# First attention of a transformer kernel: a new order of projections, placing, weighings and denominators on the engines, and the second norm's statistics in two pieces

### What is the reference?

```python
x = L0_attn_x                                      # (32, 256, 128) f32
x = x + _L0_attn_ref(_layernorm(x, axis=-1), L0_attn_W_qkv, L0_attn_W_out)
x = x + _L0_ffn_ref(_layernorm(x, axis=-1), ...)   # two layers

def _L0_attn_ref(x, W_qkv, W_out):                 # 16 heads of 8
    qkv = jnp.einsum('bti,oi->bto', x, W_qkv)
    q, k, v = jnp.split(qkv.reshape(B, T, 48, 8).transpose(0, 2, 1, 3), 3, axis=1)
    q, k = _apply_rope(q, cos_sin), _apply_rope(k, cos_sin)
    scores = jnp.einsum('bhqd,bhkd->bhqk', q, k) / np.sqrt(8)
    scores = jnp.where(causal[None, None], scores, -jnp.inf)
    attn = jax.nn.softmax(scores, axis=-1)
    o = jnp.einsum('bhqk,bhkd->bhqd', attn, v)
    return jnp.einsum('bti,oi->bto', o.transpose(0, 2, 1, 3).reshape(B, T, 128), W_out)
```

### What was edited?

No instruction is added or removed. On TensorE `transpose_x` moves from slot 2 to 1, `project_swapped` from 7 to 3 and ahead of `project_qk`, which moves from 4 to 5; `transpose_max` from 4 to 3; the second placing from 9 to 11; the third weighing from 5 to 6, the fourth from 10 to 8 (both now ahead of the spreading of that slot). On VectorE the second `align_den` moves from 11 to 9 and the second `normalize` from 12, ahead of that slot's maximum, to 11; `set_max` from 4 to 3; the second `add_max` from 9 to 11; the two rotations change their order. The second norm's `bn_stats` move from 10 to 8 and its `bn_aggr` to 14. ScalarE copies the transposed input in slot 1 (before: 3), inverts the second denominator in slot 9 (before: 11), and fills the last slots in 9 (before: 8), behind those two.

```diff
--- before.py
+++ after.py
@@ -346,7 +346,6 @@
                 last.then_inc(xT_mm, 1)
 
             def project_qk(s, par):
-                pe.wait_ge(xT_set, count(s, 1))
                 if live(s - 1):
                     pe.wait_ge(slots_set, 2 * count(s - 1, 4, 2))
                 for i in range(2):
@@ -354,7 +353,7 @@
                 last.then_inc(qk_mm, 1)
 
             def project_swapped(s, par):
-
+                pe.wait_ge(xT_set, count(s, 1))
                 for i in range(2):
                     last = nc.tensor.matmul(bank_7[:, i * T:(i + 1) * T], w_qk[:, 2 + i, :], xT[par][:], start=True, stop=True)
                 last.then_inc(swap_mm, 1)
@@ -504,30 +503,34 @@
                 for k in range(16):
                     if k % 2 == 0:
                         scores(p, k, par)
-                    if k == 4 and live(p - 1):
-                        transpose_max(p - 1)
+                    if k == 6 and live(p - 2):
+                        weigh(p - 2, 2, par)
+                    if k == 8 and live(p - 2):
+                        weigh(p - 2, 3, par)
                     if live(p):
                         if k in (0, 2, 8):
                             spread(p, {0: 1, 2: 2, 8: 3}[k])
                         if k == 11:
                             project_v(p, par)
+                    if k == 0 and live(p - 2):
+                        weigh(p - 2, 1, par)
+                    if live(p + 1):
+                        if k == 1:
+                            transpose_x(p + 1)
+                        if k == 3:
+                            project_swapped(p + 1, 1 - par)
                     if live(p - 1):
-                        if k in (5, 9):
-                            place_max(p - 1, k // 9, 1 - par)
+                        if k == 3:
+                            transpose_max(p - 1)
+                        if k in (5, 11):
+                            place_max(p - 1, k // 11, 1 - par)
                         if k == 13:
                             weigh(p - 1, 0, 1 - par)
-                    if live(p - 2):
-                        if k in (0, 5, 10):
-                            weigh(p - 2, {0: 1, 5: 2, 10: 3}[k], par)
-                        if k in (14, 15):
-                            project_out(p - 2, k - 14)
+                    if live(p - 2) and k in (14, 15):
+                        project_out(p - 2, k - 14)
                     if live(p + 1):
-                        if k == 2:
-                            transpose_x(p + 1)
-                        if k == 4:
+                        if k == 5:
                             project_qk(p + 1, 1 - par)
-                        if k == 7:
-                            project_swapped(p + 1, 1 - par)
                         if k == 12:
                             spread(p + 1, 0)
 
@@ -538,13 +541,15 @@
             dve.wait_ge(const_in, 16 * N_CONST)
             nc.vector.tensor_copy(sel[:].rearrange("p a b c n -> p (a b c n)"), sel_raw[:]).then_inc(sel_set, 1)
 
-            def norm_stats(s, st, mv, st_sem, mv_sem, done):
+            def norm_sums(s, st, st_sem, mv_sem):
 
                 if live(s - 1):
                     dve.wait_ge(mv_sem, count(s - 1, 2, 1))
                 dve.sem_inc(dve_held, 1)
                 for i in range(TILES):
                     nc.vector.bn_stats(st[:, i, :], tile(xa, s, i)).then_inc(st_sem, 1)
+
+            def norm_moments(s, st, mv, st_sem, mv_sem, done):
                 if live(s - 1):
                     dve.wait_ge(done, count(s - 1, 1))
                 for i in range(TILES):
@@ -607,49 +612,51 @@
 
             def period(p, par):
                 for k in range(16):
-                    if k == 12 and live(p - 2):
-                        normalize(p - 2, 1)
                     if k % 2 == 0 and live(p):
                         row_max(p, k, par)
-                    if k == 10 and live(p - 3):
-                        dve.wait_ge(xa_set, count(p - 3, 1))
-                        norm_stats(p - 3, stats2, mean_var2, stats2_set, mv2_set, z_set)
-                    if live(p - 1):
-                        if k == 0:
-                            cut_rest(p - 1, 1 - par)
-                        if k == 2:
-                            cut_low(p - 1)
-                        if k == 4:
-                            set_max(p - 1, 1 - par)
-                    if k == 14 and live(p):
-                        cut_high(p, par)
                     if live(p - 2):
-                        if k in (1, 11):
-                            align_den(p - 2, k // 11)
-                        if k == 3:
-                            normalize(p - 2, 0)
+                        if k in (1, 9):
+                            align_den(p - 2, k // 9)
+                        if k in (3, 11):
+                            normalize(p - 2, k // 11)
                         if k == 15:
                             dve.wait_ge(out_mm, count(p - 2, 2, 1))
                             nc.vector.tensor_tensor(xa[:, rows(p - 2), :], xa[:, rows(p - 2), :],
                                                     bank_m[:, 0:T].rearrange("p (t d) -> p t d", d=D), ALU.add).then_inc(xa_set, 1)
-                    if k == 1 and live(p - 1):
-                        cut_middle(p - 1)
-                    if k in (5, 9) and live(p - 1):
-                        add_max(p - 1, k // 9, 1 - par)
+                    if live(p - 1):
+                        if k == 0:
+                            cut_rest(p - 1, 1 - par)
+                        if k == 1:
+                            cut_middle(p - 1)
+                        if k == 2:
+                            cut_low(p - 1)
+                        if k == 3:
+                            set_max(p - 1, 1 - par)
+                        if k in (5, 11):
+                            add_max(p - 1, k // 11, 1 - par)
+                    if k == 14 and live(p):
+                        cut_high(p, par)
+                    if live(p - 3):
+                        if k == 8:
+                            dve.wait_ge(xa_set, count(p - 3, 1))
+                            norm_sums(p - 3, stats2, stats2_set, mv2_set)
+                        if k == 14:
+                            norm_moments(p - 3, stats2, mean_var2, stats2_set, mv2_set, z_set)
                     if live(p + 1):
-                        if k == 6:
-                            dve.wait_ge(qk_mm, count(p + 1, 1))
+                        if k == 5:
+                            dve.wait_ge(swap_mm, count(p + 1, 1))
                             if live(p):
                                 dve.wait_ge(qk_set, count(p, 1))
+                            nc.vector.tensor_tensor(rot_s[:], bank_7[:].rearrange("p (a t) -> p a t", a=2), rope_s[:],
+                                                    ALU.mult).then_inc(rot_s_set, 1)
+                        if k == 7:
+                            dve.wait_ge(qk_mm, count(p + 1, 1))
                             nc.vector.tensor_tensor(rot_c[:], bank_6[:].rearrange("p (a t) -> p a t", a=2), rope_c[:],
                                                     ALU.mult).then_inc(rot_c_set, 1)
-                        if k == 7:
-                            dve.wait_ge(swap_mm, count(p + 1, 1))
-                            nc.vector.tensor_tensor(rot_s[:], bank_7[:].rearrange("p (a t) -> p a t", a=2), rope_s[:],
-                                                    ALU.mult).then_inc(rot_s_set, 1)
                     if k == 13 and live(p + 2):
                         dve.wait_ge(x_in[par], landed(p + 2, par))
-                        norm_stats(p + 2, stats, mean_var, stats_set, mv_set, xn_set)
+                        norm_sums(p + 2, stats, stats_set, mv_set)
+                        norm_moments(p + 2, stats, mean_var, stats_set, mv_set, xn_set)
 
             periods(dve, period)
 
@@ -699,12 +706,27 @@
                     s, h = e_head(p, k)
                     if k % 2 == 0 and live(s):
                         exp_head(s, h)
-                    if k in (0, 2, 8) and live(p):
-                        set_slots(p, {0: 1, 2: 2, 8: 3}[k], par)
+                    if k in (0, 2) and live(p):
+                        set_slots(p, {0: 1, 2: 2}[k], par)
                     if k == 12 and live(p + 1):
                         set_slots(p + 1, 0, 1 - par)
-                    if k in (1, 11) and live(p - 2):
-                        invert_den(p - 2, k // 11)
+                    if k == 1 and live(p - 2):
+                        invert_den(p - 2, 0)
+                    if k == 1 and live(p + 1):
+                        act.wait_ge(xT_mm, count(p + 1, 1))
+                        if live(p - 1):
+                            act.wait_ge(v_mm, count(p - 1, 1))
+                        nc.scalar.activation(xT[1 - par][:], bank_7[:, 0:T], ACT.Copy).then_inc(xT_set, 1)
+                    if k == 9:
+                        if live(p + 1):
```

(18 more changed lines are left out.)

### What did one profiled run look like?

One profiled execution on the slowest core, in us unless ns is written; L12 is line 12 of the kernel. 1 busy time (PEld: TensorE's weight loads), 2 busy tenths in 40 slices (PEclk: granted clock), 3 DMA queues, 4 the chain that ended last, 5 costly groups with the idle time before them and its releaser, 6 DMA issues. The chain is left out here.

```text
span 2369.9 us, 79421 instructions
## 1 busy us (share of the span) xinstructions
PE 2107.0 (89%) x28672; PEld 1613.7 (68%) x28672; DVE 1602.5 (68%) x3857; ACT 1197.6 (51%) x2449; POOL 942.2 (40%) x1551
## 2 busy tenths in 40 slices
PE   5988888888865999999999969859999999999699
PEld 3555555555534777777777759847777777777598
DVE  3677777777734777777777738646777777777386
ACT  1566666666632444444444438624444444444386
POOL 1455555555533333333333205433333333333055
PEclk7899999999956999999999989969999999999899
DMA  3000000000001111111111101111111111111011
GB/s 109 2 1 0 0 0 0 0 0 0 1 15 35 29 28 27 27 27 27 27 27 27 28 16 36 45 28 29 28 27 27 27 27 27 27 27 28 16 34 38
DMA packets 68751, 54.30 MB, mean 23 GB/s; under 512 B 7684, under 2 KB 66992, under 8 KB 68528
## 3 DMA queue, kind: packets, MB, share of 16 engines
q1 hardware_dynamic: 68656, 53.04, 9.2%
HBM read 10.54 MB, written 8.39 MB: 8 GB/s over the span
## 5 line engine op out<-in xcount | busy, mean ns | idle before, releaser
L795 POOL TENSOR_TENSOR b_unit<-b_rot_c,b_rot_s 128x256 f32<-128x256 f32 x512 | 387.7, 778 | 811.6 <-DVE b_rot_s L1076 509.5
L559 DVE TENSOR_REDUCE a_row_max<-quad 128x2 f32<-128x256 f32 (+1 forms) x512 | 261.0, 551 | 110.2 <-PE quad L415 107.2
L1075 DVE TENSOR_TENSOR b_rot_c<-bank,b_tab_c 128x512 f32<-128x512 f32 x256 | 176.6, 690 | 228.4 <-ACT b_sq_all L1185 221.0
L281 POOL TENSOR_SCALAR_AFFINE_SELECT a_probs<-a_probs 128x256 f32<-128x256 f32 x512 | 196.8, 409 | 267.7 <-ACT a_probs L676 266.0
L676 ACT ACTIVATE a_probs<-quad 128x768 f32<-128x768 f32 x256 | 207.7, 811 | 174.1 <-PE quad L427 152.8
L1185 ACT ACTIVATE b_sq_all<-bank 128x512 f32<-128x512 f32 x256 | 152.5, 596 | 267.0 <-PE bank L846 267.0
L1039 DVE TENSOR_REDUCE b_row_max<-quad 128x4 f32<-128x512 f32 (+1 forms) x256 | 198.8, 819 | 105.5 <-PE quad L895 105.5
L1166 ACT ACTIVATE b_probs<-quad 128x1280 f32<-128x1280 f32 x128 | 158.7, 1240 | 177.9 <-PE quad L925 177.9
L844 PE MATMUL bank<-b_hT_hi,b_w_qk_hi 128*128 128x256 f32 x512 | 175.3, 342 | 34.1 <-DVE b_rot_s L1076 25.9
L1076 DVE TENSOR_TENSOR b_rot_s<-bank,b_tab_s 128x512 f32<-128x512 f32 x256 | 174.2, 680 | 0.0
L1092 DVE TENSOR_TENSOR b_heads<-b_unit,b_rep 128x512 f32<-128x512 f32 x256 | 164.2, 683 | 0.0
(11 more groups left out here) (173 smaller groups left out, 5680.3 us busy)
## 6 DMA issues: line engine op xcount, KB each, us to landing
b_rep<-b_rn SPq DMA_DIRECT2D x256, 128.0 KB, 2.6
out<-c_res SPq DMA_DIRECT2D x64, 128.0 KB, 1.8
xa<-L_attn_x_dram SPq DMA_DIRECT2D x32, 128.0 KB, 2.1
a_sel_raw<-a_sel_dram SPq DMA_DIRECT2D x1, 1024.0 KB, 8.3
b_sq_all<-b_w_qk_dram SPq DMA_DIRECT2D x2, 512.0 KB, 3.7
c_w<-c_w_dram SPq DMA_DIRECT2D x2, 342.0 KB, 3.1
b_rope<-b_rope_dram SPq DMA_DIRECT2D x1, 512.0 KB, 3.3
b_sq_all<-b_w_v_dram SPq DMA_DIRECT2D x2, 256.0 KB, 4.2
```

The costliest lines, as they stand in the source:

```text
L281: nc.gpsimd.affine_select(out=diag, in_=diag, pattern=[[0, 2], [1, 128]], compare_op=ALU.is_ge, fill=0.0, base=0, channel_multiplier=-1).t ...
L559: nc.vector.tensor_reduce(row_maxs[par][:, i, h:h + 2], pair_s[:, :, cols], AX.X, ALU.max).then_inc(max_set, 1)
L795: nc.gpsimd.tensor_tensor(g["unit"][u][:, half, :], g["rot_c"][u % 2][:, half, :], g["rot_s"][u % 2][:, 1 - half, :], ALU.add).then_inc(s_ ...
L1075: nc.vector.tensor_tensor(g["rot_c"][u % 2][:], src, g["tab_c"][:, u % 2], ALU.mult).then_inc(s_["rot"], 1)
```

### How fast was the old version?

| what | before |
|---|---|
| time, median of 3 runs | 2367.39 us (2364.01 to 2370.98) |
| the profiled execution's own time | 2371.49 us |
| its span | 2369.9 us |
| TensorE, VectorE, ScalarE, GpSimd busy over the span | 89%, 68%, 51%, 40% |
| TensorE, VectorE, ScalarE, GpSimd busy from 50 to 680 us | 552.91, 464.37, 384.99, 334.71 us of 630 |
| the same from 400 to 500 us | 87.95, 76.59, 63.13, 55.30 us of 100 |
| granted TensorE clock from 50 to 680 us | 0.96 |

### What happened to the run time?

Run time went up by 0.55%.

| what | before | after |
|---|---|---|
| time, median | 2367.28 us (5 runs, 2364.01 to 2370.98) | 2379.36 us (5 runs, 2377.95 to 2384.53) |
| ratio to before, 95% interval | 1 | 1.0055 [1.004, 1.007] |
| span of the profiled execution | 2369.9 us | 2379.1 us |
| last residual add of the attention stage | 700.30 us | 709.63 us |
| TensorE, VectorE busy, 400 to 500 us | 87.95, 76.59 of 100 us | 91.60, 74.36 of 100 us |

The change made the kernel slower by 12 us by the medians. In the two profiled executions the span is 9.2 us longer, and all of that lies in the attention stage: the add that ends it comes 9.3 us later.

What follows compares the result with a forecast made beforehand. The closed loop of row scores, eight turns per period, was taken as the bound in attention. Turns summing to 18.8 us, 0.8 us less than now, save 26 us over 32 sequences: 2341 us, range 2311 to 2364.

Steps and rivals of the forecast that it cites:

- The loop of the row scores sets the pace: Attention stage: each of eight steps is a closed loop of mask, scores and two maxima, 2.04 us undisturbed; the period takes 19.63.
- TensorE's work was priced at full clock: Attention stage turns: estimated as 0.74 us for mask and scores plus what TensorE gets between, 18.8 us per period.
- The turn from slot 10 to 12 goes back to 2.04 us: Row maxima of slots 10 and 12: the turn, 3.57 us before, was put at 2.04 us after the change.
- The first 1.53 us go nearly whole: Twelfth slot's maximum: 1.53 us lost behind the second normalizing should go nearly whole, with denominator and normalizing ordered earlier.
- What TensorE loses in one slot it gets in another: TensorE, 88% busy, no matmul removed: what goes is refilled by moved weighings (0.86 us) and swapped projection (1.13 us).
- The rival that was named: Exponentials waiting for the third weighing, and input copy before slot 2's exponential: 0.6 us each gives 2380 us; slower 0.10.

### Why was the prediction wrong?

**The outcome.** 2341 us was forecast (2311 to 2364) and 2379.36 us measured; before it was 2367.28 us. The main cause is that TensorE's granted clock, 1.00 throughout the steady part before, falls to 1.2 GHz once in most periods of the new order, behind a light stretch between the scores of slots 10 and 12, from which the change took the fourth weighing. Shown: with the v projection of slot 11 computed a second time in this stretch, and nothing else changed, the clock stays at 1.00 and the kernel takes 2361.6 us, 17.8 us less than the changed one and 5.7 us less than the one before it. With the same amount of idle work in slot 3 the falls stayed and the kernel took 2392.1 us, and the second v projection in the kernel before changed nothing (2366.8 us).

**The loop of the row scores sets the pace: right.** The prediction read the stage as eight closed turns of scores and maxima, 2.04 us each when undisturbed. At full clock its eight turns, 18.8 us in sum, stand against 19.33 us measured. Seven of them sum to 16.49 us where 16.79 us was forecast, each within 0.2 us of its forecast. Its 0.74 us for mask and scores and 1.02 us for the maxima add up to 1.76 us, so 0.28 us of an undisturbed turn has no name in it.

**The step that failed: TensorE's work was priced at full clock.** The prediction took 0.74 us for mask and scores in each turn, a length of the kernel before at a clock of 1.00, and had no term for a fall. It set the turn from slot 12 to 14 at 2.2 us. At full clock that turn takes 2.26 us, but in a period with a fall 3.1 to 3.7 us: from the mask's start to the work behind the scores TensorE needs 1.26 us there instead of 0.73, and for the output projection 1.82 instead of 1.16 us. Such a period takes mostly 20.3 to 20.8 us instead of 19.3 us. The first 28 intervals between residual adds average 20.27 us, where 18.8 us was forecast and 19.66 us stood before.

**The turn from slot 10 to 12 goes back to 2.04 us: wrong by 0.8 us.** It fell from 3.57 to 2.84 us only. The normalizing no longer stands in the way, but the change also puts ScalarE's filling of the last slots behind the high part and the inverse of the second denominator, and the mask of slot 12 waits 0.86 us for it. The prediction priced what moved on TensorE and VectorE and left out that ScalarE fills the last slots later. With the slots filled in slot 8 again the turn takes 2.55 us; with that and the second v projection together the kernel takes 2351.1 us, 10.5 us less than with the second v projection alone (2361.6 us).

**The first 1.53 us go nearly whole: half right.** With only the fourth weighing and the second denominator moved to earlier slots in the kernel before, the turn gave back 1.43 us, but the turns from slot 8 to 10, where the weighing now stands, and from 12 to 14 became 0.4 and 0.2 us longer. It leaves 0.82 us per period, and 2348.7 us. That is 30.7 us faster than the whole change, and the 0.8 us per period that the prediction gave the whole.

**What TensorE loses in one slot it gets in another: right, and more so.** From slot 4 to 8 two turns fell from 5.68 to 4.48 us, but the one from 2 to 4 rose from 2.04 to 3.08 us with the swapped projection in it. With the slots filled in slot 8 and the v projection twice, the whole reordering takes 18.84 to 19.02 us per period at full clock; the weighing and denominator moved alone take 18.77 to 18.87 us. The new order of the projections and placings is worth nothing even at full clock.

The Trainium skill, page "TensorE: Matmul & The Clock Gate", section "Part 1: The HAM clock gate", says that a gate passes TensorE's clock by how busy the engine has lately been, and names two states, half and full rate. The trace agrees on the two rates: 1.00 or 0.50 in the short stretches on both sides of a fall. On how busy it agrees in part: work added ahead of the falls ends them, but TensorE was busy 1.63 of 2.50 us ahead of a fall and only 1.44 of 2.50 us at the same place in the kernel before, where none came. Its section "A second HAM failure mode: psum-queue depth-cycling" tells of a kernel whose engine went back and forth between the two rates because of small pauses between groups of matmuls. Here TensorE's wait in the light stretch is 0.86 us, and its clock goes back and forth as well, in fewer periods with that wait gone.

**The rival that was named: right time, wrong cause.** The other side was put at 2380 us, from exponentials that wait for the third weighing and from the copy of the transposed input ahead of slot 2's exponential. That the time is within 1 us of it is chance. ScalarE's exponentials do wait for the weighing: 34.1 us in 15 waits from 300 to 600 us. But in the kernel that takes 2351.1 us they wait just as much (36.4 us in 16), and at full clock the turn from slot 6 to 8 took 2.17 us where 2.3 was forecast. The turns from slot 0 to 2 and from 2 to 4, beside the copy, took 2.35 and 3.08 us where 2.5 and 3.1 were forecast. Neither adds the 0.6 us of the rival. Only with the last slots filled in slot 8 do the scores of slot 12 wait for an exponential, 0.27 us.

**What stays open.** What lets the clock fall in this stretch is not known. It is not TensorE's wait alone: the kernel before waits 1.06 us there and has no fall in its steady part, and with the last slots filled in slot 8, and waits of 0.27 us, the clock still fell in about every third period. Nor is it TensorE's busy time alone, as the 1.44 us above show. One thing fits all the kernels measured: those with the fourth weighing (16 matmuls on 128 rows, 0.86 us) or a second v projection between the scores of slots 10 and 12 have no fall from 100 to 600 us, and those with neither have some. With the fourth weighing and the denominator moved alone, and a wait of 0.59 us, it is one fall only. No run put the weighing alone back into the changed kernel, so this is a match and not a test. Of the 10 us between 2351.1 and the forecast 2341 us, about 6 lie in the 28 steady periods: the traces have 19.9 us less than before there (530.6 against 550.5 us), where 26 us were counted over 32 sequences. The rest was not traced.

### What carries over to other kernels?

When a change moves work of TensorE between slots, compare the granted clock in stretches of 100 us and less of both traces before anything else. More busy time for the same number of matmuls (here 2134.6 against 2107.0 us) is a sign that it ran slower. Taking work out of one place can cost more than it frees; repeating a harmless matmul there is a cheap test of it (here 17.8 us faster with more work), and the same repetition elsewhere is its control. And take each part of a large reordering alone: here one part was 18.6 us faster than the kernel before, and the whole, with the clock falls that it brought, 12 us slower.

### What did the runs show of the hardware that was not expected?

- The granted clock fell although TensorE never stood still for long: the stretch ahead of a fall had it busy 1.63 of 2.50 us, and its wait there was 0.86 us. Without that wait the clock still fell, only in fewer periods.
- The kernel before was busy for less at the same place, 1.44 of 2.50 us with a wait of 1.06 us, and kept a clock of 1.00. So neither busy time nor the longest wait foretold the falls.
- More TensorE work made the kernel faster: 93.2 to 93.7% busy at a clock of 1.00 (2361.6 us) against 91.6 to 92.5% at 0.91 to 0.95 (2379.4 us).
- A kernel whose clock falls only in some periods spreads: with the slots filled in slot 8, 2343.9 to 2376.2 us over 10 runs; with the second v projection as well, 2349.3 to 2352.2 us over 4 runs.
